# A causal convolution with x as the stationary operand, its logits from the same matmul, ahead of an expert product on Trainium2

## The edit

The convolution moves whole to TensorE, with x stationary. A set is 8 channels; its stationary operand is 128x128: 64 partitions hold 8 phases of 8 channels at a step, the other 64 the step before (and a row of ones for the bias), and its 128 columns are tokens. The moving operand, `mats`, has 64 columns that make the set's 8 channels for 8 phases and 64 that make its share of the logits. So y comes out with tokens in the partitions. Seven sets share a PSUM bank, whose last 64 columns sum their logits; ScalarE copies both out, and VectorE sums the 19 banks' logits. The first group's x is loaded doubled from DRAM; later groups load one half and VectorE copies it, one step later, into the other partitions. `mats` is built by VectorE and lies where the first expert's split weights go later. The token number is written behind each row of y, which is 1,040 floats long now, so that one scatter moves both; the separate scatter of token numbers and their reload are gone. An expert's last block starts at its last 128 rows, and a fixed fill of the first 128 rows of each expert's region, early, replaces the computed fill. The block ends without a drain of GpSimd.

```diff
+SIDE = PHASES * CH
+USED = SIDE - CH
+LOGITS = PHASES * EXPERTS
+PACK = 8
+PACKS = SETS // PACK
+X_RING = 6
+PER_BANK = HALF // SIDE - 1
+BANKS = -(-SETS // PER_BANK)
+CONV_BANKS = 6
...
+    v = x.reshape(GROUPS, GROUP, STEPS, PHASES, PACKS, PACK, CH)
+    v = v[:, :, :, [phase_of(r) for r in range(PHASES)]]
+    cur = v.transpose(0, 4, 3, 6, 5, 1, 2)
+    single = np.ascontiguousarray(cur[1:]).reshape((GROUPS - 1) * PACKS, SIDE, PACK * P)
+    both = np.ones((PACKS, 2, PHASES, CH, PACK, GROUP, STEPS), x.dtype)
+    for n in range(PACKS):
+        both[n, 1 - n % 2] = cur[0, n]
+        both[n, n % 2, :PHASES - 1, :, :, :, 1:] = cur[0, n, :PHASES - 1, :, :, :, :-1]
+        both[n, n % 2, :PHASES - 1, :, :, :, 0] = 0.0
+    return both.reshape(PACKS, P, PACK * P), single
...
+    out = np.zeros((2, PHASES, CH, PACKS, PACK, PHASES), w.dtype)
+    v = w.reshape(TAPS, PACKS, PACK, CH)
+    for row in range(PHASES):
+        r = phase_of(row)
         for j in range(PHASES):
+            if j >= r:
+                out[0, row, :, :, :, j] = v[TAPS - 1 - (j - r)].transpose(2, 0, 1)
+            elif row < PHASES - 1:
+                out[1, row, :, :, :, j] = v[r - j - 1].transpose(2, 0, 1)
+    out[1, PHASES - 1] = b.reshape(PACKS, PACK, CH).transpose(2, 0, 1)[..., None]
+    sides = np.empty_like(out)
+    for n in range(PACKS):
+        sides[1 - n % 2, :, :, n] = out[0, :, :, n]
+        sides[n % 2, :, :, n] = out[1, :, :, n]
+    return sides.reshape(P, SETS, PHASES)
...
+        mats = over("mats", [P, SETS, SIDE + LOGITS], w_at)
...
+        def load_y(queue, row, k, column):
+            src = y_sorted[bass.ds(row, P), :]
+            pieces = src[:, 0:H].rearrange("(t i) (q f) -> i q t f", t=4, q=4)
             for q in range(4):
                 queue.dma_start(y_blk[32 * q:32 * q + 32, k, :, :, :].rearrange("p t m f -> p t (m f)"),
+                                pieces[:, q]).then_inc(y_got[k], 16)
+            queue.dma_start(column.rearrange("p s n -> p (s n)"), src[:, H:H + 2]).then_inc(y_got[k], 16)
+        block = ctx.enter_context(nc.Block(no_gpsimd_drain=True))
...
+            sp.wait_ge(empty_ready, 2)
+            sp.dma_start(y_sorted.rearrange("(e r) n -> r e n", e=EXPERTS)[0:P, :, :],
+                         empty[:, :].unsqueeze(1).to_broadcast([P, EXPERTS, ROW])).then_inc(empty_out, 16)
+            early = GROUPS * PACKS - 4
+            for n in range(PACKS, early):
+                load_x(n)
             sp.wait_ge(first_known, 1)
+            e = sp.value_load(one_i[0:1, 0:1], min_val=0, max_val=EXPERTS - 1)
+            sp.wait_ge(mats_ready, PACKS)
+            sp.wait_ge(empty_out, 16)
+            sp.wait_ge(before_ready, 1)
+            for k in range(4):
+                load_raw(e, k)
+                load_x(early + k)
+            for c in range(4, HC):
+                load_raw(e, c)
...
+            def evict(g, b):
+                n = g * BANKS + b
+                if b == 0 and g >= 2:
+                    act.wait_ge(y_out[g % 2], TPG * 16)
+                    act.wait_ge(logit_sum, g - 1)
+                sets = bank_sets(b)
+                act.wait_ge(conv_mm, sets_done(g, sets[-1] + 1))
+                m = len(sets)
+                to = rows[g % 2][:, :, sets[0] * CH:(sets[0] + m) * CH].rearrange("p j (c i) -> p j c i", i=CH)
+                nc.scalar.copy(to, conv_bank(n)[:, 0:m * SIDE].rearrange("p (c j i) -> p j c i", j=PHASES, i=CH))
+                nc.scalar.copy(part[:, g % 2, b, :], conv_bank(n)[:, PER_BANK * SIDE:]).then_inc(conv_out, 1)
...
+            spare = BANKS - 1 - HC
+            for b in range(BANKS):
+                evict(LAST, b)
+                if spare <= b < spare + HC:
+                    act.wait_ge(conv_mm, sets_done(LAST, 2 * PACK * (b - spare + 1)))
+                    high(0, b - spare)
...
-            def band(c):
-                return (bands[:, c, :, :, :].rearrange("p s a (j i) -> p (s a) j i", i=CH),
-                        band_v[:, c, :, :, :].rearrange("p s a j -> p (s a) j").unsqueeze(3).to_broadcast([P, 2 * SUB, PHASES, CH]),
-                        const(C_CHANNEL, CH).unsqueeze(1).unsqueeze(1).to_broadcast([P, 2 * SUB, PHASES, CH]))
-            dve.wait_ge(band_in, 16)
-            dve.wait_ge(const_in, 16)
-            V.tensor_tensor(*band(0), ALU.mult).then_inc(first_bands, 1)
...
-                    y = y_pre[:, m % PRE_RING, :].rearrange("p (b t) -> p b t", b=GROUP)
-                    tap = taps[:, c, k:k + 1]
-                    if k < TAPS - 2:
-                        V.scalar_tensor_tensor(out=y, in0=x_dve(m)[:, :, k + 1:k + 1 + SEQ], scalar=tap, in1=y, op0=ALU.mult,
-                                               op1=ALU.add).then_inc(taps_done, 1)
-                        continue
-                    if m >= N_DVE:
-                        dve.wait_ge(logit_done, nth_turn(m // N_DVE - 1, N_PE + c) + 1)
-                    for b in range(GROUP):
-                        by_phase = y_all[:, N_PE + c, :].rearrange("p (j b t) -> p b t j", j=PHASES, b=GROUP)[:, b]
-                        V.scalar_tensor_tensor(out=by_phase,
-                                               in0=x_dve(m)[:, b, k + 1:k + 1 + SEQ].rearrange("p (t j) -> p t j", j=PHASES),
-                                               scalar=tap, in1=y[:, b, :].rearrange("p (t j) -> p t j", j=PHASES),
-                                               op0=ALU.mult, op1=ALU.add).then_inc(taps_done, 1)
...
+            def build_mats(n):
+                sets = slice(n * PACK, (n + 1) * PACK)
+                shape = [P, PACK, PHASES, CH]
+                spread = taps[:, sets, :].unsqueeze(3).to_broadcast(shape)
+                V.tensor_tensor(mats[:, sets, 0:SIDE].rearrange("p c (j i) -> p c j i", i=CH), spread,
+                                const(C_DELTA, CH).unsqueeze(1).unsqueeze(1).to_broadcast(shape), ALU.mult)
+                V.tensor_tensor(mats[:, sets, SIDE:].rearrange("p c (j e) -> p c j e", e=EXPERTS), spread,
+                                router[:, sets, :].unsqueeze(2).to_broadcast(shape), ALU.mult).then_inc(mats_ready, 1)
+            def double(n):
+                s = n % X_RING
+                dve.wait_ge(x_in[s], (n // X_RING + 1) * 16)
+                new, old = (1 - n % 2) * SIDE, n % 2 * SIDE
+                V.tensor_copy(xs[old:old + USED, s, :, :].rearrange("p c (b t) -> p (c b) t", b=GROUP)[:, :, 1:],
+                              xs[new:new + USED, s, :, :].rearrange("p c (b t) -> p (c b) t", b=GROUP)[:, :, :STEPS - 1]
+                              ).then_inc(doubled, 1)
...
+                dve.wait_ge(conv_out, (g + 1) * BANKS)
+                V.tensor_reduce(logits[:, :, :].rearrange("p t e -> p (t e)"),
+                                part[:, g % 2, :, :].rearrange("p n l -> p l n"), AX.X, ALU.add).then_inc(logit_sum, 1)
+                dve.wait_ge(logit_sum, g + 1)
...
-            def find_rest():
...
-                V.scalar_tensor_tensor(out=fill_i[:, 1:2], in0=end, scalar=far, in1=first_block, op0=ALU.mult, op1=ALU.add
-                                       ).then_inc(fill_ready, 1)
...
+                step(V.tensor_scalar(tail, count, -float(P), 0.0, ALU.add, ALU.max))
...
+                step(V.scalar_tensor_tensor(out=val, in0=late, scalar=float(P), in1=per_slot(tail), op0=ALU.mult, op1=ALU.min))
+                step(V.tensor_tensor(val, val, per_slot(tmp), ALU.add))
...
+            for n in range(PACKS):
+                if n == 2:
+                    dve.wait_ge(taps_in[1], 16)
+                    dve.wait_ge(router_part_in[1], 16)
+                build_mats(n)
+            for g in range(1, GROUPS):
+                n = g * PACKS
+                for k in range(4):
+                    double(n + k)
+                choose(g - 1)
+                for k in range(4, 7):
+                    double(n + k)
+                place_rows(g - 1)
+                if g == LAST:
+                    find_lead()
+                for k in range(7, PACKS):
+                    double(n + k)
+            for c in range(HC):
+                low(0, c)
             turn_blocks(0, 0, 1)
             turn_blocks(1, 1, 1)
             low_y(0, 0)
             choose(LAST)
+            low_y(1, 1)
             place_rows(LAST)
             count_slots()
...
-            def turn_and_logits(g, c):
-                n = nth_turn(g, c)
-                wait_chunk(g, c)
-                if c == 0 and g > 1:
-                    pe.wait_ge(pos_ready, g - 1)
-                for h in range(2):
-                    if n:
-                        pe.wait_ge(turn_copied, n * 2 + h - 1)
-                    for q in range(4):
-                        tr = nc.tensor.transpose(turn_ps[h][:, q * P:(q + 1) * P], y_tile(c, 4 * h + q), ident)
-                        if q == 3:
-                            tr.then_inc(turned, 1)
-                        mm = logit(g, c, 4 * h + q)
-                mm.then_inc(logit_done, 1)
```

(120 more changed lines are left out.)

535 lines of the change are left out of this document (96 added, 439 removed).

## The program it belongs to

```python
def reference(x, cond_2048, L0_cond_b, L0_ffn_w_router, L0_ffn_w_experts):
    ...
        y = jax.lax.conv_general_dilated(x, w, window_strides=(1,), padding=[(K - 1, 0)], feature_group_count=D, dimension_numbers=('NWC', 'WIO', 'NWC'))
        return y + b
    ...
        logits = jnp.einsum('bsh,eh->bse', x, w_router)
        idx = jnp.argmax(logits, axis=-1)
        all_out = jnp.einsum('bsh,efh->bsef', x, w_experts)
        out = jnp.take_along_axis(all_out, idx[:, :, None, None], axis=2)[:, :, 0, :]
        return out
    x = x + _L0_ffn_ref(_L0_cond_ref(x, cond_2048[:, None, :], L0_cond_b), L0_ffn_w_router, L0_ffn_w_experts)
    return x
```

## Baseline

| | before |
|---|---|
| median of 3 runs | 609.0 us (596.1, 609.0, 612.03) |
| profiled execution | 598.02 us, span 596.2 us |
| TensorE busy | 542.1 us (91%), granted clock 0.963 |
| VectorE busy | 339.4 us (57%) |
| ScalarE, GpSimd busy | 195.8 us, 182.6 us |
| DMA, mean over the span | 214 GB/s, 127.32 MB |
| chain that ended last | PE 66%, DVE 10%, DMA 9%, issue 5%, POOL 4%, ACT 3% |

### Its profile

The page is one execution under the profiler, slowest core; times in us unless marked ns, Lnnn a source line. Parts: engine busy times, 40 slices in busy tenths (PEclk is TensorE's granted clock), DMA queues, the critical chain, the costliest instruction groups (busy, mean ns, idle before and its releaser), DMA issues.

```text
span 596.2 us, 9922 instructions
## 1 busy us (share of the span) xinstructions
PE 542.1 (91%) x3124; PEld 471.5 (79%) x3125; DVE 339.4 (57%) x390; ACT 195.8 (33%) x347; POOL 182.6 (31%) x180
## 2 busy tenths in 40 slices
PE   5999989999279689699989999999999999999990
PEld 5999989999278478588868888888888888888880
DVE  6999888596139823232885833248334822483840
ACT  5765647646270001000551510015113300150510
POOL 4100865706414361322212313231131131312321
PEclk9999999999689899899979999999999999999996
DMA  8824937626664569655799875458755955588441
GB/s 351 314 100 146 315 147 278 256 73 266 217 239 181 234 168 353 156 175 176 210 357 315 309 238 177 140 151 292 236 157 145 337 151 169 143 292 254 136 145 45
DMA packets 53222, 127.32 MB, mean 214 GB/s; under 512 B 7915, under 2 KB 28011, under 8 KB 52771
## 3 DMA queue, kind: packets, MB, share of 16 engines
q1 hardware_dynamic: 15840, 54.29, 25.7%
q0 software_dynamic: 16192, 52.59, 25.4%
q10 hardware_dynamic: 21168, 20.16, 13.1%
HBM read 93.30 MB, written 39.99 MB: 224 GB/s over the span
## 4 chain that ended last, share of the span: by engine, by line
PE 66%; DVE 10%; DMA 9%; issue 5%; POOL 4%; ACT 3%; ACTq 1%; SPq 1%; DVEq 0%; POOLq 0%
PE ps L966 53%; DVE y_pre L616 7%; PE ps L877 6%; PE ps L908 3%; POOL y_sorted L1023 3%; PE ps L892 2%; DMA y_sorted<-y_all,fill_i 2%; PE ps L894 1%; DMA id_sorted<-token,id_pos 1%; ACT w_sb L481 1%; DMA x_row<-x_rows,idx 1%; DMA ids_all<-id_sorted 1%; DMA y_blk<-y_sorted 1%; DMA x_all<-x_t 1%; DVE w_sb L770 1%
## 5 line engine op out<-in xcount | busy, mean ns | idle before, releaser
L966 PE MATMUL ps<-w_sb,ys 128*128 128x512 f32 x1680 | 390.4, 395 | 18.5 <-DVE ys L784 12.0
L966 PEld LDWEIGHTS ps<-w_sb,ys 128*128 128x128 f32 x1680 | 320.6, 191 | 87.5 <-issue 10.8
L492 ACT CAST ys<-y_cols 128x1024 fp32r<-128x1024 f32 x36 | 37.9, 1053 | 284.0 <-DVE y_cols L779 284.0
L779 DVE STREAM_TRANSPOSE y_cols<-y_blk 128x1024 f32<-128x1024 f32 x36 | 44.7, 1243 | 142.8 <-PE ps L966 130.1
L770 DVE TENSOR_TENSOR w_sb<-w_raw,w_sb 128x1024 fp32r<-128x1024 f32 x64 | 73.7, 1218 | 38.4 <-ACT w_sb L481 38.4
L616 DVE SCALAR_TENSOR_TENSOR y_pre<-x_all,cst,y_pre 128x1024 f32<-128x1024 f32 x72 | 88.5, 1294 | 4.5 <-ACT y_pre L435 4.4
L908 PE MATMUL ps<-cst,y_all 128*128 128x128 f32 x256 | 73.7, 295 | 15.5 <-ACT rows_last L472 11.6
L877 PE MATMUL ps<-x_all,bands 128*128 128x128 f32 x640 | 76.2, 280 | 6.5 <-DMA x_all<-x_t 6.5
L877 PEld LDWEIGHTS ps<-x_all,bands 128*128 128x128 f32 x640 | 74.2, 195 | 6.2 <-issue 6.2
L481 ACT CAST w_sb<-w_raw 128x1024 fp32r<-128x1024 f32 x64 | 62.2, 1047 | 32.5 <-PE ps L966 15.5
L908 PEld LDWEIGHTS ps<-cst,y_all 128*128 128x128 f32 x256 | 53.1, 207 | 16.4 <-issue 13.7
(11 more groups left out here) (116 smaller groups left out, 183.9 us busy)
## 6 DMA issues: line engine op xcount, KB each, us to landing
w_raw<-experts SPq DMA_DIRECT2D x64, 512.0 KB, 7.1
y_blk<-y_sorted ACTq DMA_DIRECT2D x144, 128.0 KB, 3.6
x_all<-x_t SPq DMA_DIRECT2D x30, 520.0 KB, 4.7
bands<-conv_full SPq DMA_DIRECT2D x3, 1024.0 KB, 12.8
x_all<-x_t ACTq DMA_DIRECT2D x2, 520.0 KB, 6.6
y_blk<-y_sorted SPq DMA_DIRECT2D x8, 128.0 KB, 2.7
x_row<-x_rows,idx POOLq DMA_INDIRECT x33, 4.6
id_sorted<-token,id_pos POOLq DMA_INDIRECT x32
```

Source lines behind the costliest of these rows:

```text
L779: V.transpose(y_cols[k][:, :, :].rearrange("p m (t i) -> p t m i", t=4), y_blk[:, k, :, :, :]).then_inc(y_blocks, 1)
L966: mm = nc.tensor.matmul(out_ps[k][:, f * HALF:(f + 1) * HALF], ys[:, a, k, c, :], w_sb[:, (b * HC + c) * H + f * HALF:(b * HC + c) * H + ( ...
```

## Expected

Ahead of the products VectorE's taps, TensorE and ScalarE's copies hold each other up; then TensorE does products. Gains 31 - 2 + 10 + 2, about 41 us, give 557 (profiled) or 568 (median); predicted 561 us, 8 in 10 between 541 and 582.

## Measured

New time over old: 0.9379, so faster.

The changed kernel takes 563.4 us (median of 10 runs, 561.77 to 566.62) against 604.32 us of the kernel before (10 runs). The ratio is 0.9379, 95% interval 0.9337 to 0.9422: faster by 6.2%. The profiled span is 558.8 us, 37.4 us less than the 596.2 us of before.

The account below looks back on a forecast made before the run.

Parts of the forecast that it names:

- TensorE's shorter stream ahead of the products: First stage: with tap chain, transposes and separate logit matmuls removed, it ends near 142 us, 31 us earlier.
- The tap chain and the transposes as what the change removes: First stage: the change removes 88.5 us of VectorE taps, 73.7 us of TensorE transposes and the separate logit matmuls.
- 512 matmuls at 0.227 us, 116 us: First stage: what stays on TensorE is 512 f32 matmuls, 128x128 by 128, at the old convolution's pace.
- Transfers as the strongest way to slower: First stage bound by transfers: about 43 MB at 214 GB/s, 203 us, kernel ending near 627 us; chance of slower 0.02.
- The end of the first stage: Ahead of the products: 116 us of matmuls plus 7, 6 and 13 us of additions end near 142 us.
- The start: First stage: 7 us added to the matmuls for the start.
- the waits for x: First stage: 13 us added for waits on transfers (first group's doubled x, fixed fill behind it) and at group boundaries.
- the ranks: First stage: 6 us added to TensorE's matmuls for ranks.
- The gap ahead of the products: First expert's weight split waits for the matrices it overwrites; products begin some 6 us after the last convolution, 2 us worse.
- 10 us back: Products: of 12.0 us of TensorE's waits on VectorE's split of y, 10 us return as fill, scatter, reload go or move.
- The drain: Tail: of 13.4 us from the last residual to the span's end, leaving out the drain may give 2 us, a guess.

## Looking back

### Why the prediction was right

The forecast was 561 us, a gain of about 41 us, set between 557 (the profiled run less 41) and 568 (the median so far less 41). The median came out at 563.4 us and the profiled span lost 37.4 us. The mechanism was right, TensorE's shorter stream ahead of the products. That the sum came so close is in part luck: two of its terms were too good by 5 us each and another, a guess, too small by 5.

**The main cause.** The products begin 19.0 us earlier because TensorE spends 27.4 us less on the first stage (busy 151.6 to 124.2 us), while its idle time there stays (22.1 and 23.5 us) and 6.9 us are given back in the gap ahead of the products. In counts: 1,408 float32 instructions with as many loads of a stationary operand (640 of the convolution, 256 transposes, 512 of separate logits) became 1,024. In paces at the upper clock level: the old convolution's 320 matmuls at 0.227 us and the 256 transposes with their logits at 0.285 us make 146 us, the new 512 matmuls at 0.225 us make 115 (an estimate from the traces; what was measured beyond it is mostly time at the lower level). That TensorE's stream sets most of the new stage is shown by adding to it: 152 further matmuls made it 30.6 us busier and the last convolution came 18.2 us later, the rest being swallowed by waits for x and for the ranks. That the logits have to be in the same matmul is shown by taking only them out again: the same columns in two matmuls a set took the stage from 147.7 to 445.2 us and the kernel to 856.9 us. The figure is larger than the work, since that stream also ran at the durations of the lower clock level; at the 0.113 us an instruction of the upper level its 2,048 instructions would be 231 us (an estimate), still 107 us more than the 123.6 of the changed kernel.

**What is not shown.** What each of the three kinds of removed instruction was worth in the old stage, taken out alone, is open. Leaving 186 transposes out of the old kernel made its first stage 14.1 us longer, at a granted clock of 0.81 in place of 0.96, so busy time that the page lists for a kind of instruction is not what its removal gives.

**The tap chain and the transposes as what the change removes.** The forecast named VectorE's 88.5 us of taps and TensorE's 73.7 us of transposes first, and the logits beside them; but the 73.7 us overlap with the logits, and both together are 73 us of TensorE's stream. The taps did not hold the stage: with them cut to 8 tokens VectorE was 75 us less busy, and the stage ended 15.1 us later (one run, at a granted clock of 0.87), TensorE's idle time in it being 20.7 us after 22.1. What carried the sum was counting what stays, 512 matmuls at 0.227 us, 116 us; they took 123.6 us, 0.241 each.

**Transfers as the strongest way to slower.** The amount was right (43 MB forecast, 43.4 moved in the first stage of the page after) and the rate was not: 294 GB/s, where the forecast took the whole run's mean of 214. Loading x doubled in all four groups moved 12.6 MB more at 370 GB/s and cost the stage 3.4 us. So transfers do not set the stage, and VectorE's doubling is worth 6 us at most, which is not clear of the noise.

**The end of the first stage, 142 us forecast, 147.7 measured.** The start was 7.3 us for 7 forecast, the waits for x 13.9 for 13, the ranks 3.0 for 6; the matmuls took 8 us more. Their pace was forecast rightly: where nothing disturbed them, 128 instructions took 14.41 us, 0.225 us a matmul. The 8 us are mostly stretches at the lower clock level, at the start and behind waits for x: against that pace some 2.5 us in the first 176 instructions, 2.0 in the 48 behind the longest wait, and 2.5 behind two waits near the end (an estimate from the chain and the trace). The longest wait, 7.6 us, sits where forecast, at the first single load of x behind the fixed fill.

**The gap ahead of the products, 6 us forecast, 10.7 measured.** The step "some 6 us after the last convolution, about 2 us worse than now" was mis-sized; it is 6.9 us worse. VectorE, relieved of the taps, is the engine that the products wait for: its eight splits of the first expert's weights stand behind its last copy of x, run from 145.7 to 154.8 us without a pause, and two transposes of y and a split follow them to 158.3. The last piece of the weights lands 3.3 us after the last convolution and holds none of them up; but with all x loaded doubled, so that VectorE had no copies to make, the gap was 10.6 us all the same, since the weights then came late. Asking for the weights earlier in the old kernel shows the same trade: its first stage ended 11.1 us earlier, the gap grew from 3.8 to 11.3 us, and the products began only 3.6 us earlier.

**The products, 10 us back forecast, 11.0 measured.** The forecast took them from waits alone. TensorE's waits for the split of y fell from 12.0 to 3.6 us, its other waits grew a little, and 3.8 us are busy time (390.5 to 386.6 us for the same 1,689 instructions, granted clock 0.98 to 0.99). With an early fill alone in the old kernel the products took 399.7 us in place of 405.4, so the late fill with its 16 steps is 5.7 us at most. The rest of the waits is not isolated; the reload of the token numbers, which the change also drops, is the candidate, and the changed kernel has a smaller wait of the same kind, 3.6 us, on the load of the numbers behind the rows.

**The drain, 2 us forecast as a guess, 7.4 measured.** The tail fell from 13.4 to 6.0 us. With the drain put back alone it was 15.1 us and the kernel 571.2 us, 7.8 more. This term made good, by luck, part of what the gap and the first stage took.

### What to carry to other kernels

When TensorE streams float32 tiles with a new stationary operand each time, count instructions with their loads, not columns (up to the 128 columns seen here): a second result from the same stationary operand belongs in the free columns of the same matmul, not in a matmul of its own. Don't credit a removed instruction with its busy time; add up what stays, and look at the gap that opens when the next stage's inputs come from the engines just relieved, and at what stands ahead of them in those engines' order. The last microseconds behind the last instruction are worth one experiment of their own.

### What the runs showed of the hardware

A 64-column float32 matmul instruction with a 128x128 load took 0.214 us, the same as a 128-column one at the lower clock level (0.21 us). At the upper level a transpose with its logit matmul took 0.285 us, whether the logits had 64 columns or 8. The Trainium skill, "TensorE: Matmul & The Clock Gate", section "LDWEIGHTS (loading the stationary operand)", says that the time of a load goes with the columns of the stationary operand; the trace agrees in so far as both have 128 of them and the same pace.

Work left out twice went with a lower granted clock in the first stage and a longer stage: with 186 transposes fewer the clock fell from 0.96 to 0.81, and with VectorE's taps cut short, TensorE's own instructions being the same, to 0.87 (one run). Why it fell there was not tried.

The granted clock listed ahead of the first entry in a trace's clock record is no reading. It stands at 1.00 for the whole 445.2 us in which the split logits ran with matmuls of 421 ns and loads of 333 ns, which the changed kernel shows where its granted clock is 0.66; at full it shows 275 and 192. The first entry there is a rise, 455 us into the span, when the products run. The changed kernel's start shows the same on a small scale: its first entry is a rise at 12.3 us, and the matmuls ahead of it take 421 ns under a listed 1.00. Read from these durations the clock was at the lower of its two levels, 1.2 GHz, for the whole stream of split logits, with TensorE busy 438.4 of 445.2 us; what kept it there was not tried further. The Trainium skill, on the same page in the section "Seeing it yourself", warns that clock records in a trace can be unreliable; in these traces the entries themselves fit the durations, and what misleads is the 1.00 ahead of the first.

Leaving out GpSimd's drain at the end of the block saved 7.8 us between the medians (571.21 and 563.4); the tails of the two profiles, 15.1 and 6.0 us, differ by 9.1.
